# A graph layer on one core: six source pairs selected by TensorE in place of twelve, two pairs fetched row by row by SyncE

## The chip, the cores and the metric

The kernel runs on one core of a Trainium2 chip. The metric is the device time of one execution in microseconds (us); the time before is the median of three runs.

## The reference, cut to what matters

```python
# x: 6250 x 128 nodes, src and dst: 206250 edges, edge_attr_50: 206250 x 50
def reference(x, src, dst, edge_attr_50, fw1, fb1, fw2, fb2, aw1, ab1, aw2, ab2, ow1, ob1, ow2, ob2):
    h = jnp.maximum(_layernorm(x, axis=-1), 0.0)
    W = silu(edge_attr_50 @ fw1 + fb1) @ fw2 + fb2       # one filter of 128 per edge
    t = silu(h @ aw1 + ab1) @ aw2 + ab2                  # the node table, 6250 x 128
    msg = W * t[src]                                     # a row of the table per edge
    agg = segment_sum(msg, dst, num_segments=6250)
    return x + h + silu(agg @ ow1 + ob1) @ ow2 + ob2
```

The edges are sorted by `dst`, so that what is random is the row of the table that an edge reads, `t[src]`.

## The kernel before, in words

**Tiling.** The edges are cut into 202 pairs. A pair is 1024 edges: 128 partitions with `L` = 8 edges each. The program has one turn for each pair, `pair(s)` with s from 0 to 201, written on every engine. Ahead of them a first part computes the node table by chunks of nodes and stores it as `node_table` in HBM (SP, L379), and the residual (SP, L386).

**A turn.** PE computes the hidden layer of the pair two turns on (`hidden`, L1077), ACT applies silu (L504), PE makes the filters (`filters`, L1022 for the bias as a product, L1090 for the layer). DVE multiplies the filters by the source rows (`message`, L826), sums them over the eight edges of a partition (L829), multiplies by a mask (L833) and sums again (L829). PE adds the sums into windows of nodes with one-hot matrices (`pair_sums`, L1142). Some turns have a job besides: table rows for early pairs, or a piece of the output.

**Where a pair's source rows come from.** There are three ways.
- Main pairs (184): POOL issues eight indirect transfers, one for each of the `L` edges of a partition, each of 128 rows (L439). They go into `xg`, which has `XG` = 3 buffers, so POOL may be up to three main pairs ahead. For the fourth it waits for `msg_done`, the product of DVE on the pair three before. The last pair has four transfers, so there are 183 x 8 + 4 = 1468.
- Early pairs (6): POOL fetches the rows of x while the table is not there yet (L427), and PE, ACT and DVE compute their table rows later, in turns with jobs. Their turns are 36, 51, 66, 81, 96 and 111.
- Selected pairs (12): PE multiplies the table, held in SBUF as three bf16 parts (`parts`), by 0/1 matrices. DVE makes those: `marks` (L853) once for each half pair, and `selectors` (L861) one for each block of 128 nodes. A half pair needs all 49 blocks of the table, three products each (`select`, L1133), and they are spread over 7 or 8 turns with 6 or 7 blocks a turn. This goes on from turn 10 to turn 189.

**Order of the work.** Each engine's queue is the program's own order; there is no scheduler. SP has nothing to issue after the residual, until it loads `n_left` for a repair branch that these inputs don't take.

**Features.** ACT loads the edge features for `PART` = 4 pairs in one transfer (L542), into one of two buffers, when the other begins to be used.

Of the kernel before, what the change touches and what calls it, by code (L numbers as in the profile page):

```python
# [5 lines left out]
P = 128  # L6
F = 128
# [6 lines left out]
L = 2 * TPG  # L14
# [3 lines left out]
EDGE_TILES = PAIRS * L  # L18
XG = 3
SETS = 4  # L20
PART = 4
EARLY_PAIRS = 6
EPS = 1e-5

# [20 lines left out]
assert len(GROUP_OF) == PAIRS and all(STEP * (n - 1) + WIN <= 512 for _, n in GROUPS)  # L45


SEL_PAIRS = 12
SEL_HALVES = 2 * SEL_PAIRS
SEL_FROM = 10  # L50
SEL_BLOCKS = ((7, 6, 6, 6, 6, 6, 6, 6), (7, 7, 7, 7, 7, 7, 7))
SEL_MOST = max(SEL_BLOCKS[0] + SEL_BLOCKS[1])
SEL_STEP = sum(len(b) for b in SEL_BLOCKS)
assert all(sum(b) == NODE_TILES for b in SEL_BLOCKS)
# [15 lines left out]
assert max(SEL_TURNS) < PAIRS - 3  # L70


PIECES = [(i, min(8, NODE_TILES - i)) for i in range(0, NODE_TILES, 8)]
assert len(PIECES) + 2 < SEL_FROM


EARLY_TURNS = tuple(SEL_TURNS[r] + SEL_STEP // 2 + 3 for r in range(EARLY_PAIRS))
MAIN_TURNS = [s for s in range(PAIRS) if s not in EARLY_TURNS + SEL_TURNS]
assert len(MAIN_TURNS) == PAIRS - len(EARLY_TURNS + SEL_TURNS)
MAIN_OF = {s: i for i, s in enumerate(MAIN_TURNS)}  # L80
EARLY_OF = {s: i for i, s in enumerate(EARLY_TURNS)}

# [89 lines left out]
def job_done(job):  # L172
    return JOB_COUNT[JOB_TURN[job]]
# [28 lines left out]
def run(c, d=0):  # L202

    return c + (1 + AHEAD - d)
# [4 lines left out]
    return run(s + FILL)  # L209


def gnn_layer(nc, x, e_src_t, src_t, sel_src_t, dst_t, attr_t, node_wts_t, wts_t, cols_t, rows_t, out):
    f32, i32, bf16, u8 = mybir.dt.float32, mybir.dt.int32, mybir.dt.bfloat16, mybir.dt.uint8
    ALU, ACT, AX = mybir.AluOpType, mybir.ActivationFunctionType, mybir.AxisListType

# [9 lines left out]
    with ExitStack() as ctx:  # L225
        def sb(name, shape, dt=f32):
            return ctx.enter_context(nc.sbuf_tensor(name, shape, dt))

        def sem(name):
            return ctx.enter_context(nc.semaphore(name))  # L230
# [42 lines left out]
        onehot = sb("onehot", [P, OH_SETS, 2, WIN])  # L273


        e_x = sb("e_x", [P, EARLY_PAIRS * L, F])
        e_moments = sb("e_moments", [P, 4, EARLY_PAIRS * L])
        warm = sb("warm", [P, 1])
# [6 lines left out]
        part_of = sb("part_of", [P, 2])  # L285
        sel_T = hT[:, GC:2 * GC]


        spare = sb("spare", [P, max(3 * EDGE_TILES // 2 + 4 * PAIRS, SEL_MOST * GC)])
        sel_hot = spare[:, 0:SEL_MOST * GC].bitcast(bf16).rearrange("p (b k e) -> p b k e", b=2, k=SEL_MOST)  # L290
# [45 lines left out]
        attr_in = [sem("attr_in_a"), sem("attr_in_b")]  # L336
        gathered = [sem(f"gathered{s}") for s in range(XG)]
        half_gathered = [sem(f"half_gathered{i}") for i in range(2 * len(HALVED))]
        e_gathered = [sem(f"e_gathered{r}") for r in range(EARLY_PAIRS)]
        pe_turn, hid_done, oh_done, msg_done, masked, first_done, red_done, half_msg, half_first, half_masked, half_red, win_done, group_done = (  # L340
            sem(n) for n in ("pe_turn", "hid_done", "oh_done", "msg_done", "masked", "first_done", "red_done", "half_msg",
# [21 lines left out]
        @block.sync  # L363
        def _(sp):
            sp.dma_start(e_src[:, :], e_src_t).then_inc(e_src_in, 16)
            for c in range(N_CHUNKS):
                for first, g, n in transfers(c):
                    sp.dma_start(xs[:, first:first + g * n, :].rearrange("p (g t) f -> p g t f", g=g), chunk_rows(x, first, g, n))\
                        .then_inc(s_x[c], 16)
            sp.dma_start(dst_i, dst_t).then_inc(s_dst, 16)  # L370
            sp.dma_start(wts[:, :, :], wts_t).then_inc(s_wts, 16)
            sp.dma_start(src[:, :], src_t).then_inc(src_in, 16)

            sp.sem_inc(s_tab, 16 * AHEAD)
            for c in range(N_CHUNKS):
                sp.wait_ge(s_res, run(c))
                for first, g, n in transfers(c):
                    at = first - FIRST[c]
                    sp.dma_start(chunk_rows(table, first, g, n), res[:, at:at + g * n, :].rearrange("p (g t) f -> p g t f", g=g))\  # L379
                        .then_inc(s_tab, 16)  # L380


            sp.wait_ge(s_hx, run(N_CHUNKS - 1))
            for c in range(N_CHUNKS):
                for first, g, n in transfers(c):
                    sp.dma_start(chunk_rows(resid, first, g, n), xs[:, first:first + g * n, :].rearrange("p (g t) f -> p g t f", g=g))\  # L386
                        .then_inc(s_resid, 16)
            sp.wait_ge(s_tab, 16 * (AHEAD + table_writes(N_CHUNKS - 1)))

            n = edges_left(sp)  # L390
            with sp.If(n > 0):
                sp.wait_ge(r_msg, 1)
                for c in range(N_CHUNKS):
                    for first, g, k in transfers(c):
                        sp.dma_start(xs[:, first:first + g * k, :].rearrange("p (g t) f -> p g t f", g=g), chunk_rows(resid, first, g, k))\
                            .then_inc(resid_back, 16)
                sp.dma_start(r_dst_i, dst_t).then_inc(r_din, 16)
                with sp.Fori(0, PAIRS) as q:
                    with sp.Fori(0, 2) as half:
                        with sp.Fori(0, TPG) as j:  # L400
                            t = q * L + half * TPG + j
                            sp.wait_ge(r_msg, t + 1)
                            sp.sem_inc(r_taken, 1)
                            sp.dma_start(r_src[:, :], src_t[:, bass.ds(t, 1)],
                                         allow_slow_non_contiguous=True).then_inc(r_in, 16)
                            sp.dma_start(attr[0:NG, 0:P],
                                         attr_t.rearrange("(h n) c -> h n c", h=2)[bass.ds(half, 1), 0:NG, bass.ds(q * GC + j * P, P)]
                                         .rearrange("o n p -> n (o p)")).then_inc(r_in, 16)

        @block.gpsimd  # L410
        def _(pool):
            pool.memset(ident[:, :], 0.0).then_inc(s_pool, 1)
            pool.iota(iota[:, :], pattern=[[1, RW]], base=0, channel_multiplier=0,
                      allow_small_or_imprecise_dtypes=True).then_inc(s_pool, 1)
            pool.wait_ge(s_pool, 2)
            pool.affine_select(out=ident[:, :], in_=ident[:, :], compare_op=ALU.not_equal, fill=1.0, base=0,
                               pattern=[[-1, P]], channel_multiplier=1).then_inc(s_pool, 1)
            pool.wait_ge(s_pool, 3)
            pool.wait_ge(e_src_in, 16)


            table_at = {2: (s_tr, 0), 3: (s_res, 0), 4: (s_res, 1), 5: (s_res, 3)}
            for t in range(EARLY_PAIRS * L):
                if t % L == 0 and t // L in table_at:
                    signal, c = table_at[t // L]
                    pool.wait_ge(signal, run(c))
                pool.indirect_dma_start(e_x[:, t, :], None, x[:, :],  # L427
                                        bass.IndirectOffsetOnAxis(ap=e_src[:, t:t + 1], axis=0)).then_inc(e_gathered[t // L], 16)
            pool.wait_ge(src_in, 16)
            pool.wait_ge(s_tab, 16 * (AHEAD + table_writes(N_CHUNKS - 1)))  # L430

            for i, s in enumerate(MAIN_TURNS):


                if i >= XG:
                    pool.wait_ge(msg_done, run(MAIN_TURNS[i - XG]))
                for j in range(tiles_in(s)):
                    landed = half_gathered[2 * HALVED.index(s) + 2 * j // tiles_in(s)] if s in HALVED else gathered[i % XG]
                    pool.indirect_dma_start(xg[:, i % XG, j, :], None, table[:, :],  # L439
                                            bass.IndirectOffsetOnAxis(ap=src[:, s * L + j:s * L + j + 1], axis=0))\  # L440
                        .then_inc(landed, 16)

            n = edges_left(pool)
            with pool.If(n > 0):
                with pool.Fori(0, EDGE_TILES) as t:
                    pool.wait_ge(r_in, t * 32 + 32)
                    pool.wait_ge(r_msg, t + 1)
                    pool.sem_inc(r_taken, 1)
                    pool.indirect_dma_start(r_x, None, table[:, :],
                                            bass.IndirectOffsetOnAxis(ap=r_src[:, 0:1], axis=0)).then_inc(r_gat, 16)  # L450
# [194 lines left out]
        def _(dve):  # L645
# [251 lines left out]
            def pair(s):  # L897
# [11 lines left out]
                if s in EARLY_OF:  # L909
                    r = EARLY_OF[s]  # L910
                    rows_of = e_x[:, r * L:(r + 1) * L, :]
                    dve.wait_ge(job_taken, job_done(("second", 2 * r + 1)))
                elif s in SEL_OF:
                    rows_of = sel_rows[:, :, :]
                    dve.wait_ge(job_taken, job_done(("turned", 2 * SEL_OF[s] + 1)))
                else:
                    i = MAIN_OF[s]
                    rows_of = xg[:, i % XG, :, :]
                    dve.wait_ge(gathered[i % XG], (i // XG + 1) * 16 * L)
# [338 lines left out]
```

## Time and profile before

| | |
|---|---|
| median of 3 runs | 1941.0 us (1939.76 to 1941.98) |
| the profiled execution, its time | 1937.69 us |
| its span in the trace | 1935.8 us |
| PE busy | 88% |
| DVE busy | 77% |
| POOL busy | 75% |
| ACT busy | 19% |

The profile names an instruction by engine and line of the kernel: L439 POOL is the indirect transfer of a main pair. PEld is the loading of weights on PE. A busy share says how much of the span an engine works, not what the end waits for. For that there are the waits (who waited for whom, and how long) and the chain that ended last. "issue" is time in which the engine waits for nothing that the profile shows: the next instruction is being issued. SPq and ACTq are the queues in which SP and ACT issue transfers.

### The profile page before, as it was taken

The numbers are of one execution on the slowest core, as the hardware profiler recorded it, in microseconds if no ns is written. First come the engines' busy times: TensorE is split into PE (matmuls) and PEld (weight loads), VectorE is DVE, ScalarE is ACT, GpSimd is POOL, SyncE is SP. The second block draws the span as 40 slices with busy tenths as digits, with TensorE's granted clock in tenths as the row PEclk, the third lists the DMA queues.
The fourth block names the chain that finished last, engine by engine and source line by source line (L and its number), as shares of the span: only waits on it lengthen the run. The fifth ranks groups of instructions, "written<-read, shape, count | busy, mean of one in ns | idle before, by whom it ended". The sixth has DMA issues, their size and how long they took to land.

```text
span 1935.8 us, 24135 instructions
## 1 busy us (share of the span) xinstructions
PE 1710.5 (88%) x9208; PEld 1057.7 (55%) x9385; DVE 1498.2 (77%) x2778; ACT 360.3 (19%) x442; POOL 1453.0 (75%) x1523
## 2 busy tenths in 40 slices
PE   4467889999999999999999999899898897998755
PEld 3255555655656666656565565565464554555544
DVE  7598677878878788797887887777787787777655
ACT  5333122222212221111111111111111111111110
POOL 7677777777777777777777777777777777777775
PEclk9778999999999999999999999999999999998886
DMA  5643222332322323223232232232232223222321
GB/s 192 213 122 97 80 79 75 108 85 74 108 85 85 103 80 106 86 81 106 80 98 78 79 113 80 78 110 84 78 104 86 74 83 108 80 80 78 100 69 53
DMA packets 76661, 181.82 MB, mean 94 GB/s; under 512 B 26816, under 2 KB 37184, under 8 KB 70144
## 3 DMA queue, kind: packets, MB, share of 16 engines
q0 software_dynamic: 48512, 99.45, 19.3%
q10 hardware_dynamic: 21648, 69.22, 10.6%
q1 hardware_dynamic: 6384, 11.58, 1.7%
q8 instruction: 75, 1.23, 0.3%
q14 instruction: 42, 0.34, 0.1%
HBM read 170.50 MB, written 9.63 MB: 93 GB/s over the span
## 4 chain that ended last, share of the span: by engine, by line
POOL 71%; issue 23%; DVE 2%; DMA 2%; PE 1%; ACT 0%; POOLq 0%; SPq 0%; ACTq 0%; DVEq 0%
POOL xg L439 71%; DMA node_table<-res 1%; DMA xg<-node_table,src 1%; DVE sums L829 1%; PE banks L1018 0%; PE banks L1013 0%; DVE banks L826 0%; DMA rows<-in_rows 0%; DVE banks L833 0%; DVE stats L712 0%; ACT mid L478 0%; DVE spare L861 0%; DVE res L726 0%; ACT hs L471 0%; DVE bias_rows L706 0%
## 5 line engine op out<-in xcount | busy, mean ns | idle before, releaser
L439 POOL DMA_INDIRECT xg<-node_table,src x1468 | 1406.1, 958 | 452.4 <-issue 446.5
L1133 PE MATMUL banks<-spare,parts 128*128 128x512 bf16 x3386 | 786.7, 382 | 7.3 <-issue 0.2
L1133 PEld LDWEIGHTS banks<-spare,parts 128*128 128x128 bf16 x3528 | 348.5, 100 | 389.4 <-issue 20.1
L829 DVE TENSOR_REDUCE sums<-banks 128x128 f32<-128x1024 f32 (+1 forms) x408 | 493.9, 1211 | 13.6
L826 DVE TENSOR_TENSOR banks<-banks,xg 128x1024 f32<-128x1024 f32 (+1 forms) x186 | 225.8, 1214 | 345.8 <-DMA xg<-node_table,src 336.0
L1090 PEld LDWEIGHTS banks<-wts,hid 128*128 128x128 f32 x3224 | 455.0, 204 | 39.4 <-issue 8.9
L1090 PE MATMUL banks<-wts,hid 128*128 128x128 f32 x3224 | 454.2, 287 | 12.9 <-DVE sums L829 10.1
L504 ACT ACTIVATE hid<-banks,cols 128x1024 f32<-128x1024 f32 x202 | 224.6, 1112 | 990.5 <-PE banks L1077 957.0
L861 DVE TENSOR_SCALAR spare<-sel_marks 128x512 bf16<-128x512 bf16 x1176 | 278.6, 304 | 24.4 <-PE banks L1077 23.0
L1022 PE MATMUL banks<-bias_rows,ones_b 128*128 128x512 bf16 x394 | 156.3, 397 | 126.4 <-DVE sums L829 125.9
L833 DVE TENSOR_TENSOR banks<-banks,other 128x1024 f32<-128x1024 f32 (+1 forms) x204 | 248.7, 1219 | 7.0
L1077 PE MATMUL banks<-attr,wts 50*128 50x512 f32 x806 | 234.3, 657 | 3.3 <-ACT hid L504 2.8
L1142 PEld LDWEIGHTS banks<-onehot,sums 128*128 128x128 f32 x816 | 110.3, 196 | 135.9 <-issue 128.7
L1022 PEld LDWEIGHTS banks<-bias_rows,ones_b 128*128 128x128 bf16 x429 | 44.6, 104 | 189.7 <-DVE sums L829 166.2
L1142 PE MATMUL banks<-onehot,sums 128*128 128x88 f32 x816 | 137.1, 295 | 5.9 <-DVE sums L829 5.9
L1077 PEld LDWEIGHTS banks<-attr,wts 50*128 50x128 f32 x806 | 62.9, 191 | 30.4 <-ACT hid L504 5.3
L818 DVE SCALAR_TENSOR_TENSOR onehot<-iota,ends,onehot 128x88 f32<-128x88 f32 x202 | 62.9, 311 | 7.2
L427 POOL DMA_INDIRECT e_x<-in_x,e_src x48 | 45.8, 953 | 16.9 <-issue 14.0
L816 DVE TENSOR_SCALAR onehot<-iota,ends 128x88 f32<-128x88 f32 x202 | 55.7, 276 | 0.1
L1007 PE MATMUL banks<-ident,hs 128*128 128x128 f32 x97 | 14.6, 285 | 23.6 <-ACT hs L471 22.6
L853 DVE SCALAR_TENSOR_TENSOR sel_marks<-sel_src,part_of,sel_hi 128x512 bf16<-128x512 uint8 x48 | 33.9, 748 | 0.8
L605 ACT COPY hT<-banks 128x512 f32<-128x512 f32 x24 | 14.1, 586 | 94.4 <-PE banks L1133 90.4
(109 smaller groups left out, 462.1 us busy)
## 6 DMA issues: line engine op xcount, KB each, us to landing
attr<-in_attr ACTq DMA_DIRECT2D x50, 1024.0 KB
xg<-node_table,src POOLq DMA_INDIRECT x1468, 2.5
sel_src<-in_sel_src ACTq DMA_DIRECT2D x24, 256.0 KB, 3.4
hs<-node_table ACTq DMA_DIRECT2D x6, 512.0 KB, 4.1
resid_s<-residual ACTq DMA_DIRECT2D x8, 256.0 KB, 2.8
out<-res ACTq DMA_DIRECT2D x8, 256.0 KB, 2.2
parts<-in_x SPq DMA_DIRECT2D x3, 512.0 KB, 7.1
node_table<-res SPq DMA_DIRECT2D x3, 512.0 KB, 3.3
```

The lines of the kernel that those rows point to most:

```text
L439: pool.indirect_dma_start(xg[:, i % XG, j, :], None, table[:, :], bass.IndirectOffsetOnAxis(ap=src[:, s * L + j:s * L + j + 1], axis=0))\
L504: act.activation(hid[:, s % 2, 0:n], hid_ps[:, 0:n], ACT.Silu, bias=cols[:, 0:1]).then_inc(hid_done, 1)
L818: dve.scalar_tensor_tensor(out=to[:, 1, :], in0=nodes, scalar=ends[:, 1, s:s + 1], in1=to[:, 0, :], op0=ALU.is_equal, op1=ALU.subtract).th ...
L826: dve.tensor_tensor(to, to, rows_of, ALU.mult).then_inc(signal, 1)
L829: return dve.reduce_sum(sums[:, at, m, :], of.rearrange("p j f -> p f j"), AX.X)
L833: dve.tensor_tensor(to, to, other[:, t:t + n].rearrange("p (j o) -> p j o", o=1).to_broadcast([P, n, F]), ALU.mult).then_inc(signal, 1)
L861: last = dve.tensor_scalar(sel_hot[:, s % 2, i, :], sel_marks[:, k % 2, :], float(k // 2 + 1), None, ALU.is_equal)
L1022: pe.matmul(to[:, 0:n_tiles * P], ones_b[:, :], bias_rows[:, kind, 0:n_tiles, :].rearrange("p j f -> p (j f)"), start=True, stop=False)
L1077: i = pe.matmul(hid_ps[:, GC * half:GC * half + GC], fw1_s[at, :], attr[at, cols_of], start=True, stop=True)
L1090: i = pe.matmul(to[:, j * P:(j + 1) * P], hid[:, s % 2, at], w["fw2_s"][:, :], start=False, stop=j == TPG - 1)
L1133: step = pe.matmul(sel_ps, parts[:, m, k, :], sel_hot[:, s % 2, i, :], start=k == 0 and m == 0, stop=last)
L1142: i = pe.matmul(sum_ps[:, to:to + WIN], sums[:, at, m, :], onehot[:, s % OH_SETS, m, :], start=False, stop=stop and m == 1)
```

## The change

The change moves pairs between the ways in which source rows come.
- `SEL_PAIRS` goes from 12 to 6, with three or four blocks a turn in place of six or seven, still in turns 10 to 189. A selected pair is done every 30 turns: 41, 71, 101, 131, 161, 191.
- Two pairs, of turns 98 and 188, are new "row pairs". SP loads their 2048 source indices into registers, 32 at a time, and issues one transfer of one row (512 bytes) for each. The first pair's rows go into a tile of their own, the second's into `e_x`, in the place of the early pair of turn 36. DVE waits in those turns for four semaphores that the transfers count up.
- The other four of the six pairs become main pairs: 188 in place of 184.
- `PART` goes from 4 to 3, so that ACT has 67 or 68 feature transfers of three pairs' features.
- The early pairs' turns stay, and the bias is a product of PE as before.

```diff
-PART = 4
+PART = 3
-SEL_PAIRS = 12
+SEL_PAIRS = 6
-SEL_BLOCKS = ((7, 6, 6, 6, 6, 6, 6, 6), (7, 7, 7, 7, 7, 7, 7))
+SEL_BLOCKS = ((4, 4, 4, 4) + (3,) * 11,) * 2
+ROW_TURNS = (98, 188)
+ROW_TILES = (L, L)
+ROW_OF = {s: m for m, s in enumerate(ROW_TURNS)}
+ROW_PAIRS = len(ROW_TURNS)
+ROWS_AT_ONCE = 32
+ROW_SIGNALS = 4
-EARLY_TURNS = tuple(SEL_TURNS[r] + SEL_STEP // 2 + 3 for r in range(EARLY_PAIRS))
-MAIN_TURNS = [s for s in range(PAIRS) if s not in EARLY_TURNS + SEL_TURNS]
+EARLY_TURNS = tuple(SEL_FROM + 26 + SEL_STEP // 2 * r for r in range(EARLY_PAIRS))
+MAIN_TURNS = [s for s in range(PAIRS) if s not in EARLY_TURNS + SEL_TURNS + ROW_TURNS]
...
+        row_first = sb("row_first", [P, L, F])
+        def row_x(m):
+            return row_first[:, :, :] if m == 0 else e_x[:, (m - 1) * L:m * L, :]
...
             sp.wait_ge(s_hx, run(N_CHUNKS - 1))
+            sp.dma_start(row_src, row_src_t).then_inc(row_src_in, 16)
...
+            sp.wait_ge(row_src_in, 16)
+            for m in range(ROW_PAIRS):
+                if m > 0:
+                    sp.wait_ge(msg_done, run(EARLY_TURNS[m - 1]))
+                for q in range(ROW_TILES[m] * P // ROWS_AT_ONCE):
+                    _, nodes = nc.values_load_multi_w_load_instructions(
+                        row_src[q:q + 1, m * ROWS_AT_ONCE:(m + 1) * ROWS_AT_ONCE], engines=[sp.engine], min_val=0, max_val=NODE_TILES * P - 1,
+                        skip_runtime_bounds_check_because="a source index is one of a node")
+                    for i, node in enumerate(nodes):
+                        p, j = divmod(q * ROWS_AT_ONCE + i, ROW_TILES[m])
+                        sp.dma_start(row_x(m)[p:p + 1, j, :], table[bass.ds(node, 1), :]).then_inc(row_in[m][q % ROW_SIGNALS], 16)
...
+                elif s in ROW_OF:
+                    m = ROW_OF[s]
+                    rows_of = row_x(m)
+                    for landed in row_in[m]:
+                        dve.wait_ge(landed, 16 * ROW_TILES[m] * P // ROW_SIGNALS)
```

The program as it is issued, at three places. First SP after the residual is stored. Before, the load of `n_left` follows at once:

```order
23 L386 DMA residual<-parts 128x256
24 L359 TENSOR_LOAD n_left [waits s_left,s_tab]
25 L359 ISA x2
26 L391 COMPARE_AND_BRANCH
```

Now the same place of SP; `moments` is where the indices lie, and L417 is a row:

```order
23 L403 DMA residual<-parts 128x256
24 L412 TENSOR_LOAD moments [waits row_src_in,s_tab]
25 L417 ISA
26 L417 DMA row_first<-node_table 1x128
27 L417 ISA
28 L417 DMA row_first<-node_table 1x128
```

So each row costs SP a register instruction and a transfer, and a load of registers comes ahead of every 32 rows (64 in all). SP's queue goes from 50 entries to 4210. Nothing else that the pairs need is in that queue.

Second, PE in a turn with selection, before (L1133 is `select`, `spare` the 0/1 matrices):

```order
512 L1022 MATMUL banks<-bias_rows,ones_b 128x512 [waits red_done]
513 L1090 MATMUL banks<-wts,hid 128x128 [waits hid_done]
514 L1090 MATMUL banks<-wts,hid 128x128 x3
515 L1022 MATMUL banks<-bias_rows,ones_b 128x512
516 L1090 MATMUL banks<-wts,hid 128x128 x4
517 L1077 MATMUL banks<-attr,wts 128x512 [waits hid_done]
518 L1077 MATMUL banks<-attr,wts 128x512
519 L1133 MATMUL banks<-spare,parts 128x512 [waits sel_made]
520 L1133 MATMUL banks<-spare,parts 128x512 x17
```

And such a turn now (L1176 is `select`, L1065, L1133, L1120 and L1185 are bias, filters, hidden layer and sums):

```order
514 L1065 MATMUL banks<-bias_rows,ones_b 128x512
515 L1133 MATMUL banks<-wts,hid 128x128 x4
516 L1120 MATMUL banks<-attr,wts 128x512 [waits job_taken,hid_done]
517 L1120 MATMUL banks<-attr,wts 128x512
518 L1176 MATMUL banks<-spare,parts 128x512 [waits sel_made]
519 L1176 MATMUL banks<-spare,parts 128x512 x8
```

The selection of a turn goes from 18 or 21 products to 9 or 12, in the same place of the turn; the rest of PE's turn stays.

Third, what DVE waits for in the turns whose pair is not a main one. These are its products in turns 96, 98 and 101 now (L862 is `message`):

```order
928 L862 TENSOR_TENSOR banks<-banks,e_x 128x1024 [waits job_taken]
...
944 L862 TENSOR_TENSOR banks<-banks,row_first 128x1024 [waits row_in0_2,row_in0_3,row_in0_1,row_in0_0]
...
972 L862 TENSOR_TENSOR banks<-banks,sel_rows 128x1024 [waits job_taken]
```

Turn 98 was a main pair's before and waited for `gathered`; it now waits for SP's 1024 rows. POOL's own queue has the same form at both times: L439 x1468 before, and 1500 of the same transfer now (L475).

## Rows read from the trace of the kernel before

**Rows 1.** The page's head, its busy times, and POOL in 40 slices of the span.
```profile
span 1935.8 us, 24135 instructions
PE 1710.5 (88%) x9208; PEld 1057.7 (55%) x9385; DVE 1498.2 (77%) x2778; ACT 360.3 (19%) x442; POOL 1453.0 (75%) x1523
POOL 7677777777777777777777777777777777777775
```

**Rows 2.** Waits: engine, line <- waited for: us in total, times, longest us.
```profile
POOL xg L439 <- issue: 446.5, 1465, 0.3
POOL xg L439 <- DVE banks L826: 0.6, 2, 0.3
...
DVE banks L826 <- DMA xg<-node_table,src: 336.0, 127, 5.2
...
PE banks L1022 <- DVE sums L829: 125.9, 67, 5.6
```

**Rows 3.** Line L439: durations in ns, and its transfers' landing.
```profile
L439 POOL DMA_INDIRECT xg<-node_table,src x1468: 939/944/1478, 69.9 to 1922.2; - x184
DMA to landing us min/median/max: 2.4/2.5/2.6
```

**Rows 4.** POOL's transfers, grouped: first from 200 to 1810 us, then from 1840 to 1915.
```profile
L439 POOL DMA_INDIRECT xg<-node_table,src x1276 | 1222.9, 958 | 388.9 <-issue 388.3 <-DVE banks L826 0.6
```
```profile
L439 POOL DMA_INDIRECT xg<-node_table,src x61 | 57.5, 943 | 18.6 <-issue 18.6
```

**Rows 5.** Timeline (start us, us) of one turn: transfers beside selectors.
```profile
700.95 0.94 POOL L439 DMA_INDIRECT xg<-node_table,src  x1 [0.30 <-issue]
701.65 1.69 DVE L861 TENSOR_SCALAR spare<-sel_marks 128x512 bf16<-128x512 bf16 x7
702.20 1.02 POOL L439 DMA_INDIRECT xg<-node_table,src  x1 [0.30 <-issue]
703.53 0.95 POOL L439 DMA_INDIRECT xg<-node_table,src  x1 [0.30 <-issue]
```

**Rows 6.** Groups of the selection: count | busy us, mean ns | idle before.
```profile
L1133 PE MATMUL banks<-spare,parts 128*128 128x512 bf16 x3386 | 786.7, 382 | 7.3 <-issue 0.2
L861 DVE TENSOR_SCALAR spare<-sel_marks 128x512 bf16<-128x512 bf16 x1176 | 278.6, 304 | 24.4 <-PE banks L1077 23.0
L853 DVE SCALAR_TENSOR_TENSOR sel_marks<-sel_src,part_of,sel_hi 128x512 bf16<-128x512 uint8 x48 | 33.9, 748 | 0.8
```

**Rows 7.** Transfers issued by SP and ACT, and register instructions of SP and POOL.
```profile
0.76 0.39 SPq L365 DMA_DIRECT2D e_src<-in_e_src  x1
6.97 0.44 SPq L370 DMA_DIRECT2D spare<-in_dst  x1
67.65 8.14 SPq L386 DMA_DIRECT2D residual<-parts  x9
```
```profile
L542 ACTq DMA_DIRECT2D attr<-in_attr x49: 334/335/1041, 123.3 to 1860.0; - x49
L359 SPq TENSOR_LOAD <-n_left x1: 471/471/471, 81.6 to 81.6; - x1
```
```profile
1908.93 0.03 POOLq L359
```

**Rows 8.** Stretches: busy us (instructions) of each engine, PE's granted clock, DMA share, GB/s.
```profile
50.00:100.00 50.00, 23.88 (x117) 16.82 (x120) 28.36 (x54) 15.30 (x12) 34.02 (x37) 0.70 0.63 208
700.00:750.00 50.00, 49.68 (x280) 30.37 (x285) 44.07 (x80) 10.73 (x15) 37.95 (x40) 1.00 0.34 100
1850.00:1900.00 50.00, 27.16 (x125) 21.23 (x125) 27.71 (x32) 5.85 (x6) 37.81 (x41) 0.80 0.25 68
```

**Rows 9.** Timeline of DVE: products in turns 55 to 57, then 190 to 192.
```profile
601.35 1.23 DVE L826 TENSOR_TENSOR banks<-banks,xg 128x1024 f32<-128x1024 f32 x1 [5.10 <-DMA xg<-node_table,src]
608.22 1.22 DVE L826 TENSOR_TENSOR banks<-banks,sel_rows 128x1024 f32<-128x1024 f32 x1
614.99 1.21 DVE L826 TENSOR_TENSOR banks<-banks,xg 128x1024 f32<-128x1024 f32 x1
```
```profile
1835.36 1.23 DVE L826 TENSOR_TENSOR banks<-banks,sel_rows 128x1024 f32<-128x1024 f32 x1
1841.04 1.23 DVE L826 TENSOR_TENSOR banks<-banks,xg 128x1024 f32<-128x1024 f32 x1
```

**Rows 10.** Timeline: the first and the last transfer of POOL.
```profile
69.95 0.94 POOL L439 DMA_INDIRECT xg<-node_table,src  x1 [5.31 <-DMA node_table<-res]
1922.18 0.94 POOL L439 DMA_INDIRECT xg<-node_table,src  x1 [0.30 <-issue]
```

More of the change, by code:

```diff
@@ L70 @@
 assert max(SEL_TURNS) < PAIRS - 3
+ROW_TURNS = (98, 188)
[4 more added lines that the diff above has]
+ROW_SIGNALS = 4
 PIECES = [(i, min(8, NODE_TILES - i)) for i in range(0, NODE_TILES, 8)]
 assert len(PIECES) + 2 < SEL_FROM
-EARLY_TURNS = tuple(SEL_TURNS[r] + SEL_STEP // 2 + 3 for r in range(EARLY_PAIRS))
-MAIN_TURNS = [s for s in range(PAIRS) if s not in EARLY_TURNS + SEL_TURNS]
-assert len(MAIN_TURNS) == PAIRS - len(EARLY_TURNS + SEL_TURNS)
+EARLY_TURNS = tuple(SEL_FROM + 26 + SEL_STEP // 2 * r for r in range(EARLY_PAIRS))
+MAIN_TURNS = [s for s in range(PAIRS) if s not in EARLY_TURNS + SEL_TURNS + ROW_TURNS]
+assert len(MAIN_TURNS) == PAIRS - len(EARLY_TURNS + SEL_TURNS + ROW_TURNS)
 MAIN_OF = {s: i for i, s in enumerate(MAIN_TURNS)}
@@ L209, in after, with gnn_layer @@
     return run(s + FILL)
-def gnn_layer(nc, x, e_src_t, src_t, sel_src_t, dst_t, attr_t, node_wts_t, wts_t, cols_t, rows_t, out):
+def gnn_layer(nc, x, e_src_t, src_t, sel_src_t, row_src_t, dst_t, attr_t, node_wts_t, wts_t, cols_t, rows_t, out):
     f32, i32, bf16, u8 = mybir.dt.float32, mybir.dt.int32, mybir.dt.bfloat16, mybir.dt.uint8
@@ L273, in gnn_layer @@
         onehot = sb("onehot", [P, OH_SETS, 2, WIN])
+        row_src = moments.rearrange("p m t -> p (m t)")[0:L * P // ROWS_AT_ONCE, 0:ROW_PAIRS * ROWS_AT_ONCE].bitcast(i32)
+        row_first = sb("row_first", [P, L, F])
         e_x = sb("e_x", [P, EARLY_PAIRS * L, F])
@@ L338, in gnn_layer @@
         half_gathered = [sem(f"half_gathered{i}") for i in range(2 * len(HALVED))]
+        row_rest = sem("row_rest")
+        row_src_in = sem("row_src_in")
+        row_in = [[sem(f"row_in{m}_{i}") for i in range(ROW_SIGNALS)] for m in range(ROW_PAIRS)]
         e_gathered = [sem(f"e_gathered{r}") for r in range(EARLY_PAIRS)]
@@ L430, in _, with rest_of_rows @@
             pool.wait_ge(s_tab, 16 * (AHEAD + table_writes(N_CHUNKS - 1)))
+            def rest_of_rows(m):
+                for j in range(ROW_TILES[m], L):
+                    pool.indirect_dma_start(row_x(m)[:, j, :], None, table[:, :],
+                                            bass.IndirectOffsetOnAxis(ap=src[:, ROW_TURNS[m] * L + j:ROW_TURNS[m] * L + j + 1], axis=0))\
+                        .then_inc(row_rest, 16)
             for i, s in enumerate(MAIN_TURNS):
+                for m, r in enumerate(ROW_TURNS):
+                    if ROW_TILES[m] < L and MAIN_TURNS[i - 1] < r < s:
+                        pool.wait_ge(msg_done, run(EARLY_TURNS[m - 1]))
+                        rest_of_rows(m)
                 if i >= XG:
@@ L912, in pair @@
                     dve.wait_ge(job_taken, job_done(("second", 2 * r + 1)))
+                elif s in ROW_OF:
[3 more added lines that the diff above has]
+                        dve.wait_ge(landed, 16 * ROW_TILES[m] * P // ROW_SIGNALS)
+                    if ROW_TILES[m] < L:
+                        dve.wait_ge(row_rest, 16 * sum(L - n for n in ROW_TILES[:m + 1]))
                 elif s in SEL_OF:
@@ L1234 @@
     attr[:, :NG] = features.reshape(PAIRS, P, 2, TPG, NG).transpose(2, 4, 0, 3, 1).reshape(2, NG, PAIRS * GC)
+    row_src = np.zeros((L * P // ROWS_AT_ONCE, ROW_PAIRS, ROWS_AT_ONCE), src_p.dtype)
+    for m, s in enumerate(ROW_TURNS):
+        nodes = src_p[s, :, :ROW_TILES[m]].reshape(-1, ROWS_AT_ONCE)
+        row_src[:len(nodes), m] = nodes
+    row_src = row_src.reshape(-1, ROW_PAIRS * ROWS_AT_ONCE)
     arrays = {
@@ L1239 @@
         "sel_src": np.ascontiguousarray(src_p[list(SEL_TURNS)].reshape(SEL_PAIRS, P, 2, TPG).transpose(0, 2, 3, 1).reshape(SEL_HALVES, GC)),
+        "row_src": row_src,
         "dst": np.ascontiguousarray(dst_p.transpose(1, 0, 2).reshape(P, EDGE_TILES)),
```

## The prediction, made before the changed kernel ran

> **What bounds the kernel now.** PE has the highest busy share, 88% [rows 1], and it would be the natural suspect. The busy share does not tell what the end waits for, so I read the waits next. DVE's product waited 336.0 us for transfers of POOL, in 127 turns; PE waited 125.9 us for DVE's sums; and POOL waited for DVE 0.6 us in all [rows 2]. So PE waits for DVE, DVE for POOL, and POOL for nobody. Its idle time of 446.5 us is "issue", some 0.3 us ahead of each of the 1465 transfers: part of the price of a transfer, not room. The slices say the same, since POOL shows a 7 in all but a few at the ends [rows 1]: it is "75% busy" and never free.
>
> The period of a transfer comes from its first and last start [rows 10]: 1922.18 - 69.95 = 1852.2 us for 1467 periods, 1.2626 us each. The kernel is 70 us of node table, 1467 periods and 13.6 us from the start of the last transfer to the end of the span (1935.8). A main pair costs eight periods, 10.1 us, and a pair whose rows come in another way costs POOL nothing. So the time follows from one count: how many transfers POOL issues.
>
> **The change, part by part.**
>
> *POOL's transfers.* Twelve selected pairs become six, two pairs go to SP, and four come back to POOL: 1468 transfers become 1500. 32 x 1.2626 = +40.4 us, with nothing that could cover it, because POOL has no wait to fill.
>
> *The period itself.* It need not stay 1.2626. I compared stretches with and without selection [rows 4]. From 200 to 1810 us a transfer takes 958 ns, from 1840 to 1915 us, where no turn selects, 943 ns; the idle time ahead is 0.305 us in both. One turn shows where the 15 ns come from [rows 5]: transfers take 0.94 or 0.95 us, and the one that starts inside DVE's seven selectors takes 1.02. The excess over a quiet period is small in all: 1467 x (1.2626 - 1.248) = 21 us, with 1.248 = 943 + 305 ns. If each of the 180 selecting turns costs 0.08 us, that is 14 of the 21, and the rest lies with the marks and some DVE work of the first turns. After the change DVE makes half as many selectors (1176 to 588) and marks (48 to 24) [rows 6], still in 180 turns. What comes back has two bounds. If one transfer in each turn is still struck, only the marks' share returns, about 2 us. If the cost goes with the length of the selectors, half of the 21 returns, about 10 us. A burst of three or four selectors lasts 0.9 to 1.2 us (at 0.304 each), about one period or less, so it will often but not always strike; I take 8 us.
>
> The Trainium skill has a rule for this ("SBUF — State Buffer", the box on the "DVE blocks DMA" trap): while VectorE runs an operation in a two-port mode, GpSimd can't write descriptors for its transfers, and is released when that operation ends plus about 115 ns. The trace agrees in the direction. By the rule's figure a struck transfer would be held up to 304 + 115 ns, an estimate of 75 us over 180 turns and 38 us back from halving, which would nearly cancel the extra transfers; the rows show 0.08 us in place of 0.42, and the measurement decides.
>
> *PE.* Selection is 786.7 us of PE's busy time [rows 6], and half of it goes: some 390 us less. It is off the path, since PE waits for DVE and DVE for POOL, so I cost it at nothing. The work that hides it is POOL's 10.1 us a turn. PE then idles more, and its granted clock may fall from 1.00. From 1850 to 1900 us, with no selection, the clock is granted at 0.80 (a mean over stretches at 2.4 and at 1.2 GHz), PE is busy 27.16 of 50 us, and POOL still issues 41 transfers [rows 8]. Add 9 to 12 products a turn, at 786.7 / 3528 = 0.22 us each (24 half pairs x 49 blocks x 3 products, of which the trace kept 3386), 2.4 us a turn and 3 at that clock: 5.4 + 3 = 8.4 us, below 10.1. What remains is a loss of cover in the turns that cost POOL nothing, where PE and DVE must do an extra turn from their slack.
>
> *Turns without POOL.* There are 14 now (6 early, 6 selected, 2 by rows) where there were 18. The closest are turns 96, 98 and 101. A turn whose rows are there takes 6.8 us with a selection of 18 products (601.35 to 608.22 to 614.99) and 5.7 without (1835.36 to 1841.04) [rows 9]. At 6.8 us three extra turns cost 20 us, and each main turn gives back 3.3, while the three buffers let POOL run on for up to 30 us. I take no stall of POOL; the bound above is one turn's overrun at each of the close groups, 7 us.
>
> *SP's rows.* SP is empty from 76 us on [rows 7], so what counts is a deadline. POOL has 91 main pairs ahead of turn 98, and reaches it at 70 + 91 x 10.1 = 989 us; it has 176 ahead of turn 188, at 1848. For 1024 rows by 989 SP may take 0.89 us a row, and for 2048 by 1848 0.86. No row shows a transfer with a register address. The nearest are flat transfers of SP and ACT: 0.39 and 0.44 us, and 335 ns as a median; a register instruction takes 0.03 and a load 0.471 [rows 7]. Below, 0.34 a row; above, SP's residual transfers, 8.14 / 9 = 0.90, or ACT's longest, 1.04. A single row has the simplest shape of all, so I stay with the flat ones: 0.44 + 0.03 = 0.47, plus a load each 32 rows, 0.49. The first pair has landed by 76 + 1024 x 0.49 = 580 us and the second by 1080, 400 and 770 us ahead of need. The cost is nothing. Should the cover go, at 0.90 the last row comes at 1920 where 1848 was wanted: +70 us.
>
> *DMA traffic.* The rows add 2048 small transfers. POOL's period did not follow traffic: from 50 to 100 us the DMA share was 0.63, and the transfers there were no longer than elsewhere, 34.02 / 37 = 0.92 us, cut edges included [rows 8]. They land in 2.4 to 2.6 us [rows 3], three pairs ahead of need in general. `PART` = 3 gives ACT 17 more issues of 335 ns [rows 7], while ACT is busy 19%: nothing. SP's transfer of the indices sits ahead of the residual's and delays it by 0.4 us, which ACT waits for before turn 0; POOL has two or three pairs in hand there. The start and the end keep their 70 and 13.6 us.
>
> *The sum.* Against the profiled execution: 1937.7 + 40.4 - 8 = 1970.1 us. The median of the runs shown is 3.3 us above that execution, so the predicted median is 1973 us, +32 us or 1.7%.
>
> **The rivals.**
>
> *A. POOL's period does not recover (0.13).* Each selecting turn still strikes a transfer: +38 to +40 us, 1979 to 1982. For it speaks that the price in rows 5 is one struck transfer a turn whatever the number of selectors.
>
> *B. All the contention goes (0.05).* Then 1499 periods of 1.248 = 1870.8 against 1852.2: +19 us, 1960. Against it speaks that half of the selectors stay. It also is the floor of the mechanism in which DVE holds transfers up, since no more than the 21 us of excess can come back; the skill's rule named above cannot bring the time below it.
>
> *C. SP is late (0.08).* A row takes over 0.86 us, because a register address or a single row costs more than the flat transfers. Turn 188 waits, and POOL stops three pairs later. At 0.90 +70 on top, 2040 us; at 1.04 the last row comes at 2240, some 390 late: near 2330. The profile speaks against it only by likeness.
>
> *D. PE or DVE becomes the bound around the extra turns (0.06).* With less work PE's clock is down when turns 96 to 101 or 188 to 191 come, a turn takes 9 us and more, and POOL waits for the product three pairs back: 5 to 15 us, 1980 to 1990. Against it: with rows at hand PE works without pause and the clock in such stretches is 1.00 [rows 8].
>
> *E. Not slower (0.02).* POOL's transfers get so much quicker with less selection that they pay for the 32 more. It decides at a period of (1852.2 / 1499) = 1.2356 us. The shortest transfer of all 1468 takes 939 ns [rows 3], 1.244 with its issue time, so even the best one is above that point. It would need POOL to be slowed by something that the trace's own quiet stretch still has. The time would be 1941 or less.
>
> **How the numbers follow.** My forecast has the remaining 0.66: the extra transfers, less 4 to 12 us. Its own range is 1968 to 1978. Eight times in ten takes in A, the lower part of D, and errors of 3 us between executions: 1965 to 1988. C and B stay outside. A measurement here tells no change from about 0.2%, 4 us. Everything but E is above that: slower 0.97, within 0.2% 0.01, faster 0.02.
>
> **What would show it.** Right: 1500 transfers with a period near 1.257 us, first start near 70 us, last near 1954; POOL's wait for DVE below some 5 us; PE's busy time lower by some 390 us with a clock granted below 1.00 in mid-span; DVE's wait for POOL's transfers longer than 336 us; no wait of DVE for rows in turns 98 and 188; rows issued at about 0.5 us each, done near 1100 us. Wrong: a wait at turn 98 or 188 (C), POOL waiting for DVE in several places (D), or a period unchanged at 1.263 (A) or as low as 1.248 (B).

## The result, and the profile after

The changed kernel takes 1969.16 us in the median of six runs (1967.63 to 1970.69), against 1941.48 us (1939.76 to 1941.98) for the kernel before on the same chip. The ratio is 1.0144, with a 95% interval of 1.0131 to 1.0158: slower by 25 to 31 us. The forecast was 1973 us in a range from 1965 to 1988.

The profiled execution took 1963.43 us, with a span of 1961.5. It lies 5.7 us below the median of the six runs, where the one before lay 3.8 below (3.3 below the median of its first three). The page's head, its busy times and slices, for comparison with [rows 1]:

```profile
span 1961.5 us, 26096 instructions
PE 1466.8 (75%) x7440; PEld 978.3 (50%) x7573; DVE 1348.0 (69%) x2154; ACT 346.4 (18%) x418; POOL 1472.5 (75%) x1555
POOL 7777777777777777777777777777777777777775
PEclk9778889889998899889898898898898898888876
```

PE went from 88% to 75%, DVE from 77% to 69%, and the kernel got slower. POOL shows the same 75% at both times: it waits for next to nobody at either, and the issue time ahead of each transfer does not count as busy. The waits (who waited for what: us in total, times, longest us), which answer to [rows 2]:

```profile
DVE banks L862 <- DMA xg<-node_table,src: 542.2, 159, 6.0
POOL xg L475 <- issue: 456.7, 1498, 0.3
...
PE banks L1065 <- DVE sums L865: 373.6, 153, 5.2
...
PE banks L1120 <- DMA attr<-in_attr: 10.5, 2, 5.8
```

The time that PE and DVE no longer work, they wait. DVE's wait for POOL's transfers rose by 206 us, PE's wait for DVE by 248 us. POOL's own line, against [rows 3] and [rows 10]:

```profile
L475 POOL DMA_INDIRECT xg<-node_table,src x1500: 940/944/1476, 66.4 to 1948.0; - x188
its engine sat idle before it (us, times) until:
  issue: 456.7, 1498
  DMA node_table<-res: 1.5, 1
  DVE banks L862: 0.3, 1
```

From the first to the last start are 1881.7 us for 1499 periods: 1.2553 us each, where it was 1.2626. The longer stretch is 1881.7 - 1852.2 = 29.4 us. The first transfer started 3.5 us sooner in this execution, and the end after the last start stayed at 13.5 us, so the span grew by 25.7.

The same groups of POOL as [rows 4], first from 200 to 1830 us, then from 1870 to 1945 us, where no turn selects:

```profile
L475 POOL DMA_INDIRECT xg<-node_table,src x1300 | 1234.8, 950 | 396.4 <-issue 396.1 <-DVE banks L862 0.3
```
```profile
L475 POOL DMA_INDIRECT xg<-node_table,src x61 | 57.6, 943 | 18.6 <-issue 18.6
```

The quiet transfer is the same 943 ns as before. With selection it is 950 ns in place of 958: the excess has halved. In the timeline the selectors now often pass without touching a transfer (start us, us), where one of [rows 5] was struck:

```profile
705.88 0.94 POOL L475 DMA_INDIRECT xg<-node_table,src  x1 [0.30 <-issue]
706.27 0.87 DVE L897 TENSOR_SCALAR spare<-sel_marks 128x512 bf16<-128x512 bf16 x3
707.13 0.94 POOL L475 DMA_INDIRECT xg<-node_table,src  x1 [0.31 <-issue]
...
736.59 1.10 DVE L897 TENSOR_SCALAR spare<-sel_marks 128x512 bf16<-128x512 bf16 x4
737.27 1.02 POOL L475 DMA_INDIRECT xg<-node_table,src  x1 [0.30 <-issue]
```

Three selectors at 706.27 us leave both transfers around them at 0.94 us; four at 736.59 us strike the one that starts among them. Counted over the whole trace, 211 periods (from one start to the next) were above 1.28 us before and 97 are now. The count by turns says the same: before, 166 of the 180 selecting turns had such a period at their selectors, now 79 have one.

SP's rows (durations in ns, first and last start in us), against the nearest rows that stood for them in [rows 7]:

```profile
L417 SPq FUSED_REGOPS  x2048: 37/37/56, 76.0 to 1072.8; - x187
L417 SPq MOVE row_first<-node_table x1024: 29/29/38, 76.1 to 572.7; - x171
L417 SPq DMA_DIRECT2D row_first<-node_table x1024: 224/225/468, 76.2 to 572.8; - x171
...
L417 SPq DMA_DIRECT2D e_x<-node_table x1024: 224/225/521, 575.3 to 1072.9; - x171
```
```profile
L412 SPq TENSOR_LOAD <-moments x64: 2116/2175/2929, 73.0 to 1057.5; - x64
```

The first pair's rows are issued by 573 us and the second's by 1073, and DVE needs them at 991 and 1842. And DVE's products around turn 98, with every turn's rows at hand:

```profile
978.13 1.22 DVE L862 TENSOR_TENSOR banks<-banks,e_x 128x1024 f32<-128x1024 f32 x1
...
984.38 1.22 DVE L862 TENSOR_TENSOR banks<-banks,xg 128x1024 f32<-128x1024 f32 x1
...
990.62 1.22 DVE L862 TENSOR_TENSOR banks<-banks,row_first 128x1024 f32<-128x1024 f32 x1
...
998.83 1.22 DVE L862 TENSOR_TENSOR banks<-banks,xg 128x1024 f32<-128x1024 f32 x1
```

A turn takes 6.2 us, or 8.2 where marks are made too, while POOL takes 10; none of them waits for rows, and POOL has its single wait of 0.3 us elsewhere in the whole trace.

### The profile page after: what moved, and what is told of

Its sections match the earlier page's. It is cut to its first block, busy times and chain, and to the rows that moved or that the text cites. A ratio compares the mean times of both kernels' runs of the same rounds, so it can differ in the third digit from the quotient of the medians.

```text
span 1961.5 us, 26096 instructions
## 1 busy us (share of the span) xinstructions
PE 1466.8 (75%) x7440; PEld 978.3 (50%) x7573; DVE 1348.0 (69%) x2154; ACT 346.4 (18%) x418; POOL 1472.5 (75%) x1555
## 4 chain that ended last, share of the span: by engine, by line
POOL 72%; issue 23%; DVE 2%; PE 1%; DMA 1%; ACT 0%; POOLq 0%; SPq 0%; ACTq 0%; DVEq 0%
POOL xg L475 72%; DMA node_table<-res 1%; PE banks L1056 0%; PE banks L1061 0%; DMA rows<-in_rows 0%; DMA xg<-node_table,src 0%; DVE sums L865 0%; DVE stats L748 0%; ACT mid L514 0%; DVE banks L862 0%; DVE res L762 0%; DVE banks L869 0%; ACT hs L507 0%; DVE bias_rows L742 0%; PE banks L1050 0%
## 5 line engine op out<-in xcount | busy, mean ns | idle before, releaser
L475 POOL DMA_INDIRECT xg<-node_table,src x1500 | 1425.5, 950 | 458.6 <-issue 456.7
L862 DVE TENSOR_TENSOR banks<-banks,xg 128x1024 f32<-128x1024 f32 (+2 forms) x190 | 231.2, 1217 | 555.6 <-DMA xg<-node_table,src 542.2
L1133 PEld LDWEIGHTS banks<-wts,hid 128*128 128x128 f32 x3224 | 545.0, 239 | 38.0 <-issue 9.8
L1133 PE MATMUL banks<-wts,hid 128*128 128x128 f32 x3224 | 540.3, 323 | 21.7 <-DVE sums L865 15.0
L1065 PE MATMUL banks<-bias_rows,ones_b 128*128 128x512 bf16 x368 | 168.2, 457 | 375.9 <-DVE sums L865 373.6
L1176 PE MATMUL banks<-spare,parts 128*128 128x512 bf16 x1692 | 404.6, 385 | 4.7 <-issue 1.6
L1065 PEld LDWEIGHTS banks<-bias_rows,ones_b 128*128 128x128 bf16 x429 | 48.2, 112 | 479.3 <-DVE sums L865 464.1
L1176 PEld LDWEIGHTS banks<-spare,parts 128*128 128x128 bf16 x1764 | 176.8, 103 | 181.5 <-issue 20.3
L1120 PE MATMUL banks<-attr,wts 50*128 50x512 f32 x806 | 246.6, 689 | 14.1 <-DMA attr<-in_attr 10.5
L1185 PEld LDWEIGHTS banks<-onehot,sums 128*128 128x128 f32 x816 | 114.0, 202 | 143.3 <-issue 135.6
L897 DVE TENSOR_SCALAR spare<-sel_marks 128x512 bf16<-128x512 bf16 x588 | 151.8, 314 | 0.7 <-PE banks L1120 0.2
L1185 PE MATMUL banks<-onehot,sums 128*128 128x88 f32 x816 | 141.1, 302 | 6.4 <-DVE sums L865 6.4
L1120 PEld LDWEIGHTS banks<-attr,wts 50*128 50x128 f32 x806 | 67.9, 206 | 44.9 <-DMA attr<-in_attr 11.1
L1061 PE MATMUL banks<-node_wts,mid 128*128 128x128 f32 x194 | 28.7, 301 | 3.5 <-ACT mid L514 3.2
L1061 PEld LDWEIGHTS banks<-node_wts,mid 128*128 128x128 f32 x194 | 27.7, 215 | 6.0 <-ACT mid L514 5.1
```

The source lines that it names most:

```text
L862: dve.tensor_tensor(to, to, rows_of, ALU.mult).then_inc(signal, 1)
L897: last = dve.tensor_scalar(sel_hot[:, s % 2, i, :], sel_marks[:, k % 2, :], float(k // 2 + 1), None, ALU.is_equal)
L1065: pe.matmul(to[:, 0:n_tiles * P], ones_b[:, :], bias_rows[:, kind, 0:n_tiles, :].rearrange("p j f -> p (j f)"), start=True, stop=False)
L1120: i = pe.matmul(hid_ps[:, GC * half:GC * half + GC], fw1_s[at, :], attr[at, cols_of], start=True, stop=True)
L1133: i = pe.matmul(to[:, j * P:(j + 1) * P], hid[:, s % 2, at], w["fw2_s"][:, :], start=False, stop=j == TPG - 1)
L1176: step = pe.matmul(sel_ps, parts[:, m, k, :], sel_hot[:, s % 2, i, :], start=k == 0 and m == 0, stop=last)
```

## The experiments

The theory: time is POOL's count of transfers times its period, and the period has a small part that DVE's selectors add. Rivals were that the count alone matters, that SP's transfers have a hidden price, that less work of PE gives time back, and that PE or DVE take over as the bound. Four kernels ran on one chip, where the kernel before took 1938.91 us (9 runs), and three on another, where it took 1941.99 us (9 runs). Differences are taken on the same chip.

**Half of the blocks, with POOL's count kept** (`half_blocks`). The kernel before, without the odd blocks of the selection, so that the rows of the selected pairs are incomplete:

```diff
-        SEL_AT[at] = (h, range(first, first + n))
+        SEL_AT[at] = (h, [k for k in range(first, first + n) if k % 2 == 0])
```

> The kernel before, with the odd blocks of the selection left out on DVE and PE (about half of selectors and products; the selected pairs' rows are then incomplete). POOL keeps its 1468 transfers. Theory: selectors on DVE hold POOL's transfers up, so the period falls from 1.2626 to about 1.256 us as in the changed kernel: 1467 x 0.0066 = 10 us less, some 1931.5 us. Rival: the shorter period comes from something else in the change, and only the count matters: 1941 us, period 1.263. In no case does PE's lower busy time alone give time back.

Measured: 1931.02 us (5 runs), ratio 0.9963 (0.9949 to 0.9977), 4 to 10 us less. POOL from 200 to 1810 us, and then in the quiet stretch from 1870 to 1915 us:

```profile
L439 POOL DMA_INDIRECT xg<-node_table,src x1280 | 1220.5, 953 | 390.3 <-issue 390.3
```
```profile
L439 POOL DMA_INDIRECT xg<-node_table,src x37 | 35.0, 946 | 11.3 <-issue 11.3
```

The excess over the quiet transfer is 7 ns where it was 15, and periods above 1.28 us are 107 where they were 211. The count is the same, so the time back comes from the selection, and the rival of 1941 us falls. This run alone does not say whether DVE's selectors or PE's products give it, since both are halved; the next one does. PE's granted clock fell to 0.892 in this profile from 0.957, and cost nothing. The period was 1.2584 and not 1.256. This execution's quiet transfer was 3 ns longer (below), which is enough to account for it; a share of the 48 marks that stayed does not show in the period.

**Selectors made twice, in the changed kernel** (`sel_twice`):

```diff
-SEL_MOST = max(SEL_BLOCKS[0] + SEL_BLOCKS[1])
+SEL_MOST = 7
...
                 for i, k in enumerate(blocks):
+                    if i < 3:
+                        dve.tensor_scalar(sel_hot[:, s % 2, 4 + i, :], sel_marks[:, k % 2, :], float(k // 2 + 1), None, ALU.is_equal)
```

> The changed kernel, with nearly every selector of DVE made twice, the copy into a place that nobody reads (1128 selectors in place of 588; marks and PE's products stay). Theory: the excess goes with the selectors' length, so the period goes back up from 1.2553 to about 1.261 us, 8 to 9 us more: 1978 us. Rival: a burst strikes one transfer a turn whatever its length, or something else made the period shorter: 1969 us.

Measured: 1974.38 us (5 runs), ratio 1.0182 (1.0168 to 1.0196) to the kernel before, against 1.0144 for the changed kernel: +7 us. POOL from 200 to 1810 us:

```profile
L475 POOL DMA_INDIRECT xg<-node_table,src x1276 | 1222.4, 958 | 389.2 <-issue 388.9 <-DVE banks L862 0.3
```

950 ns went back to 958, with 193 periods above 1.28 us in place of 97, and PE's work unchanged. Some 3 of these 8 ns are not the selectors': the quiet transfer took 947 ns in this execution (below). `after_again`, further down, is the changed kernel in an execution with the same quiet transfer, and so the better measure. There the group took 951 ns and 83 periods were long, and its span of 1966.3 us became 1975.2 with the selectors doubled: 8.9 us, where 8 to 9 were expected. The turns with a long period at their selectors are 166 of 180 again. DVE's selectors alone were changed here, so they are the cause, and the two experiments bend the same quantity both ways. Rival A of the prediction, one struck transfer a turn whatever the length, falls.

**No rows by SP** (`no_rows`). The kernel before with the new selection alone:

```diff
-SEL_PAIRS = 12
+SEL_PAIRS = 6
-SEL_BLOCKS = ((7, 6, 6, 6, 6, 6, 6, 6), (7, 7, 7, 7, 7, 7, 7))
+SEL_BLOCKS = ((4, 4, 4, 4) + (3,) * 11,) * 2
-EARLY_TURNS = tuple(SEL_TURNS[r] + SEL_STEP // 2 + 3 for r in range(EARLY_PAIRS))
+EARLY_TURNS = tuple(SEL_FROM + 26 + SEL_STEP // 2 * r for r in range(EARLY_PAIRS))
```

> The selection of the changed kernel (six pairs, three to four blocks a turn), but no rows by SP: both pairs are main pairs, PART is 4. 1516 transfers. Theory: POOL's count alone decides, +16 x 1.255 = +20 us on the changed kernel: 1989 us, with the period the same. Rival: SP's 2048 transfers slow POOL's own ones or cost a wait; then it is less than +20, and the period is lower than 1.2553 us. PE's wait for features of 10 us in the first turns is gone and gives no time back.

Measured: 1988.53 us (4 runs), ratio 1.026 (1.0244 to 1.0276). That is +49.6 us on the kernel before, or 22 more than the changed kernel's +27.7 (18 to 26 by the intervals), where 16 transfers give 20. POOL's line of durations and waits:

```profile
L439 POOL DMA_INDIRECT xg<-node_table,src x1516: 940/944/1472, 69.0 to 1970.6; - x190
its engine sat idle before it (us, times) until:
  issue: 461.7, 1515
  DMA node_table<-res: 3.9, 1
```

(1970.6 - 69.0) / 1515 = 1.2552 us, the period of the changed kernel, and at the same quiet transfer of 944 ns. So SP's 2048 transfers do not slow POOL's, and two row pairs are worth their 16 transfers.

**The first row pair too early** (`row_early`):

```diff
-ROW_TURNS = (98, 188)
+ROW_TURNS = (40, 188)
```

> The changed kernel with the first row pair in turn 40 in place of 98, when POOL reaches it at about 458 us and SP's rows have landed at 575 us. Theory: SP's rows cost nothing only because they are early; here DVE waits some 115 us in turn 40, POOL stops when its three buffers are full and starts again after the product of the third pair behind: about +100 us, 2069 us. Rival: SP would be much quicker than its queue shows it in the last execution, or POOL's buffers hide it: 1969 us.

Measured: 2067.15 us (4 runs), ratio 1.0665 (1.0649 to 1.0681), +128 us on the kernel before and +101 on the changed one. DVE's products of turns 39 to 42, then POOL around its stop:

```profile
462.80 1.22 DVE L862 TENSOR_TENSOR banks<-banks,xg 128x1024 f32<-128x1024 f32 x1
575.89 1.23 DVE L862 TENSOR_TENSOR banks<-banks,row_first 128x1024 f32<-128x1024 f32 x1 [106.57 <-DMA row_first<-node_table]
582.15 1.23 DVE L862 TENSOR_TENSOR banks<-banks,sel_rows 128x1024 f32<-128x1024 f32 x1
588.40 1.23 DVE L862 TENSOR_TENSOR banks<-banks,xg 128x1024 f32<-128x1024 f32 x1
```
```profile
490.41 0.94 POOL L475 DMA_INDIRECT xg<-node_table,src  x1 [0.30 <-issue]
589.90 0.94 POOL L475 DMA_INDIRECT xg<-node_table,src  x1 [98.55 <-DVE banks L862]
```

POOL works on for three main pairs, stops at 491 us, and starts when the product at 588.40 frees a buffer. Its 98.6 us are the loss but for 2 us. This is what the rows cost when the cover is gone, and it shows that the rows' queue on SP was read rightly.

**Twelve selected pairs and rows by SP** (`twelve_two`, `twelve_three`). The changed kernel, with the selection of before. This is the edit with three row pairs; with two, the turns are (105, 183):

```diff
-SEL_PAIRS = 6
+SEL_PAIRS = 12
-SEL_BLOCKS = ((4, 4, 4, 4) + (3,) * 11,) * 2
+SEL_BLOCKS = ((7, 6, 6, 6, 6, 6, 6, 6), (7, 7, 7, 7, 7, 7, 7))
-ROW_TURNS = (98, 188)
-ROW_TILES = (L, L)
+ROW_TURNS = (64, 124, 183)
+ROW_TILES = (L, L, L, )
-EARLY_TURNS = tuple(SEL_FROM + 26 + SEL_STEP // 2 * r for r in range(EARLY_PAIRS))
+EARLY_TURNS = tuple(SEL_FROM + 26 + SEL_STEP * r for r in range(EARLY_PAIRS))
```

> Twelve selected pairs with six or seven blocks a turn as before, and two row pairs by SP (turns 105 and 183): 1452 transfers of POOL. Theory: POOL still bounds, -16 x 1.2626 = -20 us on the kernel before of the same chip, with the period of before (1.263 us). Rival: with PE full (88% busy before, 8.85 us in a median turn) the turn of PE is now near POOL's, POOL waits for DVE's product in many places and less than half of the 20 us comes.

> The same with three row pairs (turns 64, 124 and 183; the third goes into the second early pair's place): 1444 transfers. SP needs 0.49 us a row, 500 us a pair, so the third pair has landed near 1575 us and is needed near 1740. Theory: -24 x 1.2626 = -30 us on the kernel before. Rival: PE or DVE becomes the bound around turns 56 to 71 and 116 to 131, where four or five turns in sixteen cost POOL nothing; then POOL's waits for DVE show up in the trace and the step from two to three row pairs is below 10 us.

Measured: 1917.51 us with two row pairs (4 runs), ratio 0.988 (0.9865 to 0.9895), -24 us; 1909.85 us with three (5 runs), ratio 0.984 (0.9827 to 0.9853), -32 us. The counts give -20 and -30. With two row pairs the first to the last start took 1830.9 us, 21.3 less than before; the other 3 us of the 24 are not explained, and -20 lies at the edge of the interval. POOL's waits with three, then the page's shares of the chain that ended last, and the stretch from 700 to 750 us (busy us of PE, PEld, DVE, ACT and POOL, then PE's granted clock):

```profile
POOL xg L475 <- issue: 438.8, 1439, 0.3
...
POOL xg L475 <- DVE banks L862: 1.2, 4, 0.3
```
```profile
POOL 59%; issue 19%; PE 16%; DVE 3%; DMA 2%; ACT 0%; POOLq 0%; SPq 0%; ACTq 0%; DVEq 0%
```
```profile
700.00:750.00 50.00, 50.00 (x286) 30.31 (x283) 41.84 (x73) 10.30 (x15) 37.80 (x41) 1.00 0.29 90
```

PE was busy 90% of the span, 50.00 of 50 us from 700 to 750 us, and POOL lost nothing: its four waits for DVE are of 0.3 us, as long as the issue time that stands there anyway. From 567 to 850 us its period was 1.2643 us, as in the same stretch of the kernel before. But the cover is used up there. The chain runs through PE's products in those 283 us (PE had 1% of the chain before and has 16% here), because at 838 and 848 us DVE's product ended just as POOL needed its buffer. PE is level with POOL in this stretch, so a further pair moved off POOL near it may buy less than its count; no run tried that. The step from two to three row pairs is 8 us, with a transfer count that gives 10. That is nominally below the 10 us which the rival named, but the intervals of the two ratios make it 4 to 12, and the rival's other sign, POOL's waits for DVE, is four waits in place of two, with nothing lost by them. This version beats both kernels.

**The changed kernel once more** (`after_again`), unedited.

> The changed kernel once more, as measure for the others on this chip. Theory: 1.0144 times the kernel before, period 1.255 us; POOL's first transfer starts near 69 us and not at 66.4 as in its first profile, if that start was chance.

Measured: 1968.64 us (4 runs), ratio 1.0141 (1.0125 to 1.0156). POOL's durations, and its group from 1870 to 1945 us:

```profile
L475 POOL DMA_INDIRECT xg<-node_table,src x1500: 941/947/1477, 68.9 to 1952.6; - x188
```
```profile
L475 POOL DMA_INDIRECT xg<-node_table,src x60 | 56.7, 946 | 18.3 <-issue 18.3
```

The first transfer starts at 68.9 us, as in the other profiles (68.5 to 70.1). The 66.4 of the first profile was chance; in it the node table's transfers, for which POOL waits at the start, landed sooner.

## Why the prediction was right, step by step

*The bound.* Right. POOL was read as the bound in spite of PE's 88%, and the kernels with different counts follow them: 1444, 1452, 1468, 1500 and 1516 transfers gave ratios of 0.984, 0.988, 1, 1.0144 and 1.026 to the kernel before on the same chip.

*The count.* +40.4 us for 32 transfers stands.

*The period.* Right in kind, short in size. I took 8 us back, with bounds of 2 and 10. At the period of before 1499 transfers would have taken 1892.6 us; they took 1881.7, 11 us less. The halved excess was the upper bound of the text. The mis-sized term is the relief, by the step "it will often but not always strike": 8 us assume more strikes than there were. The long periods went from 211 to 97. Seven selectors last some 1.7 us, more than a period, and struck in 166 of 180 turns; three last 0.87 us and struck in fewer than half. When a selector runs matters too. In the trace of the changed kernel, where one ran 0.2 us after the start of a transfer, 64 of 79 such transfers took over 0.96 us; where one ran 0.7 us after it, 16 of 155. So 40.4 - 11 = 29.4 us, and the runs moved by 27.7.

*The level of the number.* The forecast was 4 us too high, 3 of which are the relief. The rest is between executions. Taken alone, the start by 3.5 us lowered the profile but not the median.

*The rule on descriptors.* The prediction set aside an estimate of 38 us of relief, worked out from what the Trainium skill states in "SBUF — State Buffer" (the lockout in the box on the "DVE blocks DMA" trap, the 115 ns behind the operation's end in "A bandwidth-pool intuition that's wrong"). By that estimate the time would have been near 1943 us, and the measurement says 1969. The direction of the rule is now shown by two experiments; the hold-up of a whole selector plus 115 ns is not, since a struck transfer typically took 0.08 us more.

*PE.* Costed at nothing, and right. Its busy time fell by 244 us and not by some 390, which was the sign I had named. The selection did give back 382 (786.7 to 404.6 us), but with a granted clock of 0.879 in place of 0.957 the same products of the filters took longer (before, then after):

```profile
L1090 PE MATMUL banks<-wts,hid 128*128 128x128 f32 x3224 | 454.2, 287 | 12.9 <-DVE sums L829 10.1 <-issue 1.7
```
```profile
L1133 PE MATMUL banks<-wts,hid 128*128 128x128 f32 x3224 | 540.3, 323 | 21.7 <-DVE sums L865 15.0 <-issue 5.4
```

That cost nothing, since PE waits for DVE all the same.

*Turns without POOL.* Right: no stall, with a turn at 6.2 us where 6.8 was assumed.

*SP's rows.* Right in the sum, by parts that cancelled: (1072.9 - 76.2) / 2048 = 0.487 us a row against 0.49. The transfer itself took 225 ns and not 440; a load of 32 registers took 2.175 us and not 0.471; and there are two register instructions a row, with some 0.13 us between the entries. The margin of 400 us would have covered either error.

*The features.* `PART` = 3 was costed at nothing for ACT's sake, and I did not look at the transfer's shorter lead. PE has a new wait for them, 10.5 us in two early turns, at 116 and 146 us. It is there in every kernel with `PART` = 3 and in none with 4, `no_rows` among them. It cost no time, since POOL did not wait there.

*A slip in rival C.* Its last price does not follow: rows that end 390 us late on top of 1973 give 2363 us and not 2330. Nothing else rests on it.

## What to carry to other kernels

Find the engine that waits for nobody, count its instructions, and price a change by what it does to that count: taking work off PE, busy at 88%, bought nothing, taking half of the selectors off DVE bought 11 us through POOL's period, and the four pairs that went back to POOL cost 40 us. An idle queue such as SP's is a cheap place for many small transfers if they can start hundreds of microseconds early, and its price is a deadline rather than a duration.

## What the runs showed of the hardware that was not expected

- POOL's transfer has two levels between executions. Its median over the whole run is 944 ns in the profiles of before, the changed kernel, `no_rows`, `row_early`, `twelve_two` and `twelve_three`, and 947 ns in `half_blocks`, `sel_twice` and `after_again`, which is the changed kernel itself. Over 1500 transfers that is 3 to 5 us. What sets it stays open.
- The longest transfers beside DVE's selection stand beside the marks (0.75 us each) and not beside the selectors alone. In the profile of before, three transfers took 1.47 or 1.48 us, and each of them began 0.08 or 0.09 us after a mark did.
- Loading 32 registers from SBUF took SP 2.1 to 2.9 us, while loading one took 0.47 [rows 7].
- In `twelve_three` PE was busy 349.7 of 350 us from 550 to 900 us and POOL kept its period: three buffers between them were just enough.
